# A fused decoder layer on one core: another order for the weight splits, the gated splits and the output stages between the products of the linear attention

## The chip, the core and the metric

The kernel runs on one core of a Trainium2 chip. The metric is device time in microseconds (us) of one execution. The kernel before takes 1906.4 us, the median of three runs (1906.28 to 1906.51). Smaller is better.

The engines are named as in the profile: PE is the matrix engine (TensorE), PEld its weight load, DVE the vector engine, ACT the scalar engine, POOL the GpSimd engine, SP the engine that only issues transfers here.

## What is computed

The reference takes `x` (2 x 512 x 1024) through three sublayers, each followed by a residual and a layer norm: a linear attention with decay, 32 heads of 128; a quantised product with a context; and a block-diagonal feed-forward net on permuted columns. The change touches only the first one:

```python
qkv = silu(x @ qkv_w.T)                       # 32 heads x (q, k, v) x 128
scores = (q @ k.T) * decay                    # per head, causal
attn = scores @ v                             # the blocked scan of the reference gives the same
normed = norm_w * attn * rsqrt(mean(attn**2) + eps)
out = (sigmoid(x @ gate_w.T) * normed) @ out_w.T
x = layernorm(x + out)
```

The inputs are float32. The kernel keeps that accuracy with three half-precision matmuls for each product: hi x hi, hi x lo, lo x hi, where hi is a value rounded to 16 bits and lo what the rounding left.

## The kernel before

**Groups.** The 32 heads are worked through in 16 groups of two. For group n the program makes four large products, in this order: the gates (`gate`), the queries (`q`), the keys (`k`) and the values (`v`). Each is one call of `product_pair` (line 684). A product of two heads with all 1024 tokens is done in Winograd's form of Strassen's scheme, so it is seven block products instead of eight, called p1 to p7 here and `product(i)` in the code. Each has 12 matmuls of 128x512. They run in the order 1, 7, 2, 6, 5, 4, 3 (for `q`: 1, 2, 6, 7, 5, 4, 3).

**Banks.** Three accumulator banks (0, 1, 2) serve all seven. ACT copies bank 0 into bank 1 after p1 (`seed`), ACT copies bank 2 to the buffer `p7_copy` after p7 (line 1470), and DVE adds bank 1 and `p7_copy` into bank 2 (`u3`, line 1623). p5 and p4 wait for that `u3`. DVE's `c22` (line 1626) follows p5, and p3 waits for it. The four quarters of the result then leave through ACT and DVE: for q, k and v with a `silu` of four steps (ACT sigmoid, DVE product, ACT hi, DVE lo), for the gate with one sigmoid on ACT (`gate_out`, line 1476).

**Work of the group before.** Between those block products PE also does what group n-1 still needs: `scores(i)` and `attend(i)` for its four units (two heads, two batches) and then the output projection, `out_stage`, for four token slices s = 0..3. An output slice is again a seven-product scheme of small products (3 matmuls each), cut in four stages: stage 0 holds products 1 and 7, stage 1 holds 2 and 6, stage 2 holds 5 and 4, stage 3 holds 3 (line 45). `stages(j)` names them by one number: j // 4 is the slice, j % 4 the stage. After each stage DVE adds the bank to the accumulator (`acc`, line 1718). Stage 1 waits for an ACT copy (line 1513) after stage 0, product 5 in stage 2 for an add of stage 1, stage 3 for the first add of stage 2, and product 7 of a slice for its third bank, which the add of an earlier stage set free.

**Its operands.** The left operand of the output stages comes from seven blocks of `gated_split`: blocks 0, 1, 2 are plain gated units, S1 to S4 (blocks 3, 4, 5, 6) are sums of them. `gated` (DVE, line 1698) makes a unit, `g_sum` (POOL, line 1840) a sum, and `split_block` splits it in hi (ACT, line 1508) and lo (DVE, line 1580 through a helper). `units(i)` splits a plain unit, `sums(S)` sums, `split_sum(S)` splits a sum. Stage 1 reads blocks 1 and S2, stage 2 reads S1 and block 2, stage 3 reads S4.

**Weights.** Each weight pair arrives as float32 in `raw_pair`. `part(0)` first issues four sums on POOL (`pair_sum`, lines 1818 to 1823) and then splits two blocks (ACT line 1450, DVE line 1580, 128x1024), `part(1)` splits two more, `part(2)` splits the three blocks of sums (128x1536) and starts the next load. `wo_sum` and `wo(0..2)` do the same for the output weights. For n from 1 to 8, `stash` also quantises a piece of the context.

**What sets the order.** Nothing is scheduled at run time. `main_part` (line 717) writes one list of steps; each engine walks that list and takes its own part of each step, in order, and waits on semaphores. The dictionaries passed to `product_pair` say what stands behind each block product: `"p6": [...]` is what follows p6. A step that waits holds back everything behind it on its engine. Groups 1 to 14 have the full pattern.

Of the kernel before, what the change touches and what calls it, by code (L numbers as in the profile page):

```python
# [38 lines left out]
UNITS = (0, 1, 2, 3)  # L39

G_BLOCK = {0: 0, 2: 1, 3: 2, 1: 3}
S1, S2, S3, S4 = 3, 4, 5, 6
# [674 lines left out]
def main_part(plan):  # L717
# [8 lines left out]
    n = NG - 1  # L726
# [7 lines left out]
    def split_pair(part):  # L734
        if plan.unsplit and plan.unsplit[0]["what"][0] in ("gate", "q", "k", "vt"):
            plan.split_pair(part)
            if part == 2:
                load_next()
# [61 lines left out]
    for n in range(NG):  # L800
        first, last, stashing = n == 0, n == NG - 1, 0 < n <= B * KT // 2

        def score(i):
            return lambda: plan.scores(n - 1, UNITS[i])

        def attend(i):
            return lambda: plan.attend(n - 1, UNITS[i])

        def gated(i):
            return lambda: plan.gated(n - 1, UNITS[i])  # L810

        def stages(*steps):
            return [lambda step=step: plan.out_stage(n - 1, step // 4, step % 4) for step in steps]
# [4 lines left out]
        def part(i):  # L818
            return lambda: split_pair(i)

        def gate(r):
            return lambda: plan.gate_out(r)
# [6 lines left out]
        def units(i):  # L829

            return [lambda: plan.split_unit(i)] if blocked else []

        def sums(*blocks):
            return [lambda b=b: plan.sum_units(b) for b in blocks] if blocked else []

        def split_sum(block):
            return [lambda: plan.split_sum(block)] if blocked else []

        def wo(part):
            return lambda: split_vo(part)  # L840
# [7 lines left out]
            "p4": [gate(2), part(2)],  # L848
            "p3": [gate(1), lambda: plan.add("quant_consts")],
        } if first else {  # L850
            "p1": [part(0), part(1)] + ([score(0)] if n == 1 else []) + [part(2), wo_sum],
            "p7": [attend(0), gated(0), score(1)],
            "p6": units(0) + [attend(1), gated(1), score(2)],
            "p5": [wo(0)],
            "p4": sums(S3) + [gate(0)] + split_sum(S3) + [wo(1), attend(2), gated(2), score(3)],
            "p3": [wo(2), gate(1)] + units(2),
        }, (1, 2, 7, 6, 5, 4, 3) if first else (1, 7, 2, 6, 5, 4, 3))
        gate_rest = [gate(3), gate(2)]
        product_pair(plan, "q", n, {
# [10 lines left out]
            "p4": [part(1)],  # L870
            "p3": [part(2)],
        } if last else {
            "p1": [attend(3), gated(3)] + units(3),
            "p2": sums(S2) + split_sum(S2) + stages(0) + sums(S1),
            "p6": stages(1) + split_sum(S1) + sums(S4) + gate_rest + split_sum(S4),
            "p7": stages(2) + [part(0), part(1)],
            "p3": stages(3) + [part(2)],
        }, (1, 2, 6, 7, 5, 4, 3) if not first else (1, 7, 2, 6, 5, 4, 3))
        if not first:
# [2 lines left out]
        if last:  # L882
# [4 lines left out]
            "p5": [part(1), part(2)],  # L887
        } if first else {
            "p1": stages(4) + stages(5) + ([stash] if stashing else []),
            "p7": stages(6),  # L890
            "p2": stages(7),
            "p6": [part(0)] + stages(8) + [part(1)] + stages(9),
            "p5": stages(10) + [part(2)],
            "p4": stages(11),
            "p3": [part(0)],
        })
        if not first:
            product_pair(plan, "v", n, {
                "p1": stages(12) + [part(1)],
                "p7": stages(13) + [part(2)],  # L900
                "p2": stages(14),
                "p6": stages(15) + [lambda: plan.scores(n, UNITS[0])],
            })


# [109 lines left out]
def make_plan():  # L1015
    plan = Plan()
    main_part(plan)
    final_part(plan)
    return plan
# [910 lines left out]
```

## Time and profile before

| what | value |
|---|---|
| median of three runs | 1906.4 us |
| the profiled execution, its own time | 1906.28 us |
| its span, first to last instruction | 1904.4 us |
| PE busy | 96% of the span |
| DVE busy | 76% |
| ACT busy | 49% |
| POOL busy | 33% |
| granted PE clock, mean | 0.986 |

Times in the rows are microseconds from the start of the span. A row of the timeline has start, duration, engine, line, operation, output<-inputs and shape; what stands in brackets is how long the engine had been idle and what ended that. A recorded matmul lasts 0.38 us but the next one starts 0.215 us after it, so the distance between starts is the cost, and a longer distance is a stall. DVE, ACT and POOL rows that overlap by under 0.1 us are back to back.

### The profile page before, as it was taken

To read this page: it belongs to the slowest core of one execution; us is meant where nothing else is said; L and a number is where in the kernel's file an instruction comes from. 1 tells how busy PE (TensorE), PEld (TensorE's weight loads), DVE (VectorE), ACT (ScalarE), POOL (GpSimd) and SP (SyncE) were. 2 spreads that over 40 slices of the span, in tenths; PEclk is the share of its full clock that TensorE was granted. 3 is DMA by queue.
4 is the path that set the end of the run, shared out by engine and by line. 5 is a ranking of instruction groups with operands and counts; after the bars stand their busy time and mean duration, and the time that the engine had idled before them with its cause. 6 is when DMAs were issued, how large, how long until landed. Compare 5 with 4: busy or idle time off the path is not lost.

```text
span 1904.4 us, 26014 instructions
## 1 busy us (share of the span) xinstructions
PE 1820.4 (96%) x9193; PEld 868.7 (46%) x9193; DVE 1442.3 (76%) x1988; ACT 939.1 (49%) x1394; POOL 633.6 (33%) x512
## 2 busy tenths in 40 slices
PE   7999999999999999999999999999999999998795
PEld 5344444444444544444444445444444444564321
DVE  7677877878777787878787777777777876677856
ACT  5455454555454545545454544454454545334653
POOL 3233333334342333333343423333242432111443
PEclk9999999999999999999999999999999999998998
DMA  5112223131322222231312212131302122135322
GB/s 188 47 67 89 67 89 89 66 90 45 117 62 89 83 81 80 89 89 51 103 46 84 61 56 69 54 89 55 88 34 83 53 83 61 45 97 162 96 67 78
DMA packets 117791, 149.62 MB, mean 79 GB/s; under 512 B 67232, under 2 KB 83744, under 8 KB 117280
## 3 DMA queue, kind: packets, MB, share of 16 engines
q1 hardware_dynamic: 106208, 135.29, 22.3%
q0 software_dynamic: 2560, 8.39, 1.4%
q10 hardware_dynamic: 8896, 4.28, 0.8%
q8 instruction: 76, 1.25, 0.3%
q14 instruction: 51, 0.42, 0.1%
HBM read 119.63 MB, written 12.58 MB: 69 GB/s over the span
## 4 chain that ended last, share of the span: by engine, by line
PE 77%; DVE 13%; ACT 4%; issue 4%; POOL 1%; DMA 1%; DVEq 0%; SPq 0%; POOLq 0%; ACTq 0%
PE bank L1286 17%; PE bank L1288 17%; PE bank L1287 17%; PE bank L1259 6%; PE bank L1351 4%; PE bank L1352 3%; PE bank L1353 3%; DVE gated_split L1580 3%; PE bank L1328 2%; PE bank L1330 2%; PE bank L1329 2%; DVE acc L1718 2%; PE bank L1409 2%; PE bank L1417 1%; DVE bank L1635 1%
## 5 line engine op out<-in xcount | busy, mean ns | idle before, releaser
L1286 PE MATMUL bank<-x_blocks,w_pair 128*128 128x512 f16 (+1 forms) x1820 | 679.7, 373 | 14.9 <-DVE bank L1623 7.9
L1287 PE MATMUL bank<-x_blocks,w_pair 128*128 128x512 f16 (+1 forms) x1820 | 679.4, 373 | 0.0
L1288 PE MATMUL bank<-x_blocks,w_pair 128*128 128x512 f16 (+1 forms) x1820 | 679.4, 373 | 0.0
L1818 POOL TENSOR_TENSOR sums_pair<-raw_pair 128x512 f32<-128x512 f32 x63 | 88.7, 1408 | 580.1 <-DVE w_pair L1580 417.5
L1286 PEld LDWEIGHTS bank<-x_blocks,w_pair 128*128 128x128 f16 x1820 | 178.7, 98 | 220.7 <-DVE bank L1623 15.8
L1288 PEld LDWEIGHTS bank<-x_blocks,w_pair 128*128 128x128 f16 x1820 | 178.6, 98 | 203.5 <-issue 1.0
L1287 PEld LDWEIGHTS bank<-x_blocks,w_pair 128*128 128x128 f16 x1820 | 178.6, 98 | 191.3 <-issue 0.8
L1718 DVE TENSOR_TENSOR acc<-acc,bank 128x512 f32<-128x512 f32 x320 | 207.7, 679 | 17.6 <-PE bank L1353 17.6
L1498 ACT ACTIVATE scores_split<-bank 128x512 f16<-128x512 f32 (+1 forms) x192 | 100.5, 526 | 173.7 <-DVE bank L1681 142.0
L1580 DVE SCALAR_TENSOR_TENSOR w_pair<-raw_pair,w_pair 128x1024 f16<-128x1024 f32 x126 | 157.8, 1271 | 35.3 <-ACT w_pair L1450 35.3
L1844 POOL TENSOR_TENSOR ssq<-ssq,sig 128x512 f32<-128x512 f32 x64 | 82.8, 1294 | 293.7 <-ACT sig L1504 293.4
L1351 PE MATMUL bank<-w_vo,gated_split 128*128 128x512 f16 x392 | 149.0, 380 | 4.6 <-DVE acc L1718 3.8
L1352 PE MATMUL bank<-w_vo,gated_split 128*128 128x512 f16 x392 | 148.6, 379 | 0.0
L1353 PE MATMUL bank<-w_vo,gated_split 128*128 128x512 f16 x392 | 148.6, 379 | 0.0
L1635 DVE SCALAR_TENSOR_TENSOR bank<-bank,sig 128x512 f32<-128x512 f32 x145 | 100.5, 693 | 56.4 <-ACT sig L1486 56.3
L1486 ACT ACTIVATE sig<-bank 128x512 f32<-128x512 f32 x145 | 85.6, 591 | 94.6 <-PE bank L1288 94.6
L1450 ACT ACTIVATE w_pair<-raw_pair 128x1024 f16<-128x1024 f32 x126 | 129.2, 1049 | 0.0
L1580 DVE SCALAR_TENSOR_TENSOR scores_split<-bank,scores_split 128x512 f16<-128x512 f32 (+1 forms) x206 | 118.5, 601 | 13.3 <-ACT scores_split L1491 9.3
L1259 PE MATMUL bank<-q_units,k_units 128*128 128x512 f16 (+3 forms) x768 | 116.4, 302 | 5.1 <-DVE k_units L1580 3.1
L1580 DVE SCALAR_TENSOR_TENSOR w_pair<-sums_pair,w_pair 128x1536 f16<-128x1536 f32 x63 | 110.6, 1756 | 4.6 <-ACT w_pair L1450 2.9
L1681 DVE TENSOR_TENSOR bank<-bank,decay_sb 128x512 f32<-128x512 f32 (+3 forms) x256 | 113.5, 489 | 0.4
L1486 ACT ACTIVATE sig<-p_copy 128x512 f32<-128x512 f32 x47 | 29.6, 629 | 144.2 <-DVE p_copy L1626 144.2
(207 smaller groups left out, 2635.3 us busy)
## 6 DMA issues: line engine op xcount, KB each, us to landing
raw_pair<-w_qk SPq DMA_DIRECT2D x32, 1024.0 KB, 5.1
raw_pair<-w_gate SPq DMA_DIRECT2D x16, 1024.0 KB, 4.9
raw_pair<-w_out SPq DMA_DIRECT2D x16, 1024.0 KB, 4.9
raw_pair<-w_vt SPq DMA_DIRECT2D x15, 1024.0 KB, 4.9
decay_sb<-decay SPq DMA_DIRECT2D x32, 256.0 KB, 5.2
raw_pair<-ctx_in SPq DMA_DIRECT2D x8, 1024.0 KB, 4.8
acc<-x_t SPq DMA_DIRECT2D x4, 1024.0 KB, 11.2
ctx<-raw_pair SPq DMA_DIRECT2D x8, 512.0 KB, 3.4
```

What stands on the lines that cost most here:

```text
L1259: last = pe.matmul(out, a, b, start=m == 1, stop=m == n)
L1286: pe.matmul(out, w_hi, x_hi, start=unmet and k == 0, stop=False, skip_group_check=halves or not fresh)
L1287: pe.matmul(out, w_hi, x_lo, start=False, stop=False, skip_group_check=halves or not fresh)
L1288: mm = pe.matmul(out, w_lo, x_hi, start=False, stop=k == QT - 1, skip_group_check=halves or not fresh)
L1351: pe.matmul(out, g_hi, w_hi, start=fresh, stop=False, skip_group_check=not fresh)
L1352: pe.matmul(out, g_hi, w_lo, start=False, stop=False, skip_group_check=not fresh)
L1353: pe.matmul(out, g_lo, w_hi, start=False, stop=True, skip_group_check=not fresh).then_inc(sem["out_mm"])
L1450: act.activation(hi, src, ACT.Copy, scale=W_SCALE).then_inc(sem["w_hi"])
L1486: act.activation(c.sig32[st["gi"]][:, :], src, ACT.Sigmoid, scale=st["sign"] / W_SCALE).then_inc(sem["sig"])
L1580: return dve.scalar_tensor_tensor(out=lo, in0=src, scalar=scale, in1=hi, op0=ALU.mult, op1=ALU.subtract)
L1635: dve.scalar_tensor_tensor(out=src, in0=src, scalar=st["sign"] / W_SCALE, in1=c.sig32[st["gi"]][:, :], op0=ALU.mult, op1=ALU.mult).then_in ...
L1718: dve.tensor_tensor(dst, dst, bank, ALU.add).then_inc(sem["acc"])
```

## The change

Only the lists between the block products change: what is computed, with which instructions and how many of each, stays as it was. The lists of `gate`, `q`, `k` and `v` for groups 1 to 14 are written in another order; the gate product of group 15 shares the list of the others, without the sums and unit splits, which are empty there.

```diff
--- before.py
+++ after.py
@@ -848,12 +848,13 @@
             "p4": [gate(2), part(2)],
             "p3": [gate(1), lambda: plan.add("quant_consts")],
         } if first else {
-            "p1": [part(0), part(1)] + ([score(0)] if n == 1 else []) + [part(2), wo_sum],
-            "p7": [attend(0), gated(0), score(1)],
-            "p6": units(0) + [attend(1), gated(1), score(2)],
+            "p1": [part(0), part(1)],
+            "p7": ([score(0)] if n == 1 else []) + [attend(0), gated(0), score(1)],
+            "p2": units(0),
+            "p6": [part(2), attend(1), gated(1), gate(0), score(2), wo_sum],
             "p5": [wo(0)],
-            "p4": sums(S3) + [gate(0)] + split_sum(S3) + [wo(1), attend(2), gated(2), score(3)],
-            "p3": [wo(2), gate(1)] + units(2),
+            "p4": sums(S3) + [wo(1), attend(2), gated(2), score(3), wo(2)],
+            "p3": [gate(1)] + split_sum(S3),
         }, (1, 2, 7, 6, 5, 4, 3) if first else (1, 7, 2, 6, 5, 4, 3))
         gate_rest = [gate(3), gate(2)]
         product_pair(plan, "q", n, {
@@ -870,10 +871,10 @@
             "p4": [part(1)],
             "p3": [part(2)],
         } if last else {
-            "p1": [attend(3), gated(3)] + units(3),
-            "p2": sums(S2) + split_sum(S2) + stages(0) + sums(S1),
-            "p6": stages(1) + split_sum(S1) + sums(S4) + gate_rest + split_sum(S4),
-            "p7": stages(2) + [part(0), part(1)],
+            "p1": [attend(3), gated(3)] + units(2) + gate_rest,
+            "p2": sums(S1) + stages(0) + split_sum(S1) + units(3) + sums(S2, S4) + split_sum(S2) + [part(0)],
+            "p7": stages(1) + [part(1)] + split_sum(S4),
+            "p5": stages(2),
             "p3": stages(3) + [part(2)],
         }, (1, 2, 6, 7, 5, 4, 3) if not first else (1, 7, 2, 6, 5, 4, 3))
         if not first:
@@ -887,19 +888,16 @@
             "p5": [part(1), part(2)],
         } if first else {
             "p1": stages(4) + stages(5) + ([stash] if stashing else []),
-            "p7": stages(6),
+            "p7": stages(6) + [part(0)],
             "p2": stages(7),
-            "p6": [part(0)] + stages(8) + [part(1)] + stages(9),
-            "p5": stages(10) + [part(2)],
-            "p4": stages(11),
-            "p3": [part(0)],
+            "p6": [part(1), part(2)] + stages(8),
+            "p3": stages(9) + [part(0)],
         })
         if not first:
             product_pair(plan, "v", n, {
-                "p1": stages(12) + [part(1)],
-                "p7": stages(13) + [part(2)],
-                "p2": stages(14),
-                "p6": stages(15) + [lambda: plan.scores(n, UNITS[0])],
+            "p7": stages(10) + stages(11) + [part(1)] + stages(12) + stages(13) + [part(2)],
+            "p2": stages(14),
+            "p6": [lambda: plan.scores(n, UNITS[0])] + stages(15),
             })
```

Two places show what that makes of the queues. In both the line numbers of the changed kernel are two lower.

The first is DVE in the `q` product of one middle group, from `gated` of unit 3 to the two adds after `u3`. `k_units` and `gated32` hold the gated units in float32 there, `w_pair<-raw_pair` is `part(0)` or `part(1)` of the next weight pair, and `bank2<-bank1,p7_copy` is `u3`. Before:

```order
L1698 SCALAR_TENSOR_TENSOR k_units<-bank7,norm_w_sb,gate_units 128x512
L1580 SCALAR_TENSOR_TENSOR gated_split<-k_units,gated_split 128x512
L1635 SCALAR_TENSOR_TENSOR bank0<-bank0,sig32_0 128x512
L1580 SCALAR_TENSOR_TENSOR q_units<-bank0,q_units 128x2x256
L1580 SCALAR_TENSOR_TENSOR gated_split<-gated32,gated_split 128x512
L1718 TENSOR_TENSOR acc1<-acc1,bank5 128x512
L1718 TENSOR_TENSOR acc0<-acc0,bank3 128x512
L1718 TENSOR_TENSOR acc1<-acc1,bank4 128x512
L1580 SCALAR_TENSOR_TENSOR gated_split<-k_units,gated_split 128x512 x2
L1623 TENSOR_TENSOR bank2<-bank1,p7_copy 128x512
```

and with the change:

```order
L1696 SCALAR_TENSOR_TENSOR k_units<-bank7,norm_w_sb,gate_units 128x512
L1578 SCALAR_TENSOR_TENSOR gated_split<-k_units,gated_split 128x512
L1633 SCALAR_TENSOR_TENSOR bank0<-bank0,sig32_0 128x512
L1578 SCALAR_TENSOR_TENSOR q_units<-bank0,q_units 128x2x256
L1716 TENSOR_TENSOR acc1<-acc1,bank3 128x512
L1578 SCALAR_TENSOR_TENSOR gated_split<-k_units,gated_split 128x512 x2
L1578 SCALAR_TENSOR_TENSOR gated_split<-gated32,gated_split 128x512
L1578 SCALAR_TENSOR_TENSOR w_pair<-raw_pair,w_pair 128x1024
L1621 TENSOR_TENSOR bank2<-bank1,p7_copy 128x512
L1716 TENSOR_TENSOR acc0<-acc0,bank5 128x512
L1716 TENSOR_TENSOR acc1<-acc1,bank6 128x512
```

Before, three splits and three adds stood between the `silu` of the first quarter and `u3`; now it is one add, three splits in a row and the weight split `part(0)`. The two adds of stage 1 have moved behind `u3`.

The second is PE in the `v` product, from the last block product before the output stages. Before, each stage stood alone between block products (here stage 0 of slice 3, in banks 4 and 6, and the first matmuls of p7 behind it):

```order
L1288 MATMUL bank0<-x_blocks,w_pair 128x512
L1351 MATMUL bank4<-w_vo,gated_split 128x512
L1352 MATMUL bank4<-w_vo,gated_split 128x512
L1353 MATMUL bank4<-w_vo,gated_split 128x512
L1351 MATMUL bank6<-w_vo,gated_split 128x512
L1352 MATMUL bank6<-w_vo,gated_split 128x512
L1353 MATMUL bank6<-w_vo,gated_split 128x512
L1286 MATMUL bank2<-x_blocks,w_pair 128x512
```

Now the second product of stage 2 of slice 2 (bank 5), its stage 3 (bank 4) and the two products of stage 0 of slice 3 (bank 6, then bank 4) follow each other:

```order
L1349 MATMUL bank5<-w_vo,gated_split 128x512
L1350 MATMUL bank5<-w_vo,gated_split 128x512
L1351 MATMUL bank5<-w_vo,gated_split 128x512
L1349 MATMUL bank4<-w_vo,gated_split 128x512
L1350 MATMUL bank4<-w_vo,gated_split 128x512
L1351 MATMUL bank4<-w_vo,gated_split 128x512
L1349 MATMUL bank6<-w_vo,gated_split 128x512
L1350 MATMUL bank6<-w_vo,gated_split 128x512
L1351 MATMUL bank6<-w_vo,gated_split 128x512
L1349 MATMUL bank4<-w_vo,gated_split 128x512
L1350 MATMUL bank4<-w_vo,gated_split 128x512
L1351 MATMUL bank4<-w_vo,gated_split 128x512
```

So stages 2 and 3 of slice 2 and stages 0 and 1 of slice 3 now run with no block product between them.

## Rows read from the trace of the kernel before

**Rows 1.** The page, part 1: busy time, share and instructions of each engine.
```profile
PE 1820.4 (96%) x9193; PEld 868.7 (46%) x9193; DVE 1442.3 (76%) x1988; ACT 939.1 (49%) x1394; POOL 633.6 (33%) x512
```

**Rows 2.** Windows: length, busy us (instructions) of PE, PEld, DVE, ACT, POOL; PE clock; DMA.
```profile
1412.32:1517.46 105.14, 104.38 (x516) 49.04 (x517) 80.31 (x111) 51.29 (x79) 36.55 (x29) 1.00 0.22 66
150.36:1622.60 1472.24, 1461.70 (x7226) 686.74 (x7227) 1139.10 (x1554) 734.75 (x1098) 503.08 (x386) 1.00 0.24 74
```

**Rows 3.** Waits of PE and PEld in 150 to 1623: us in total, times, longest.
```profile
PE bank L1286 <- DVE bank L1623: 6.2, 14, 0.6
PE bank L1351 <- DVE acc L1718: 3.8, 14, 0.3
...
PEld bank L1351 <- ACT bank L1513: 14.5, 28, 0.5
```

**Rows 4.** Timeline of PE around three of the four stalls of a period.
```profile
990.75 0.38 PE L1353 MATMUL bank<-w_vo,gated_split 128*128 128x512 f16 x1
991.58 0.39 PE L1286 MATMUL bank<-x_blocks,w_pair 128*128 128x512 f16 x1 [0.44 <-DVE bank L1623]
...
898.51 0.38 PE L1353 MATMUL bank<-w_vo,gated_split 128*128 128x512 f16 x1
898.92 0.39 PE L1351 MATMUL bank<-w_vo,gated_split 128*128 128x512 f16 x1
...
918.99 0.38 PE L1288 MATMUL bank<-x_blocks,w_pair 128*128 128x512 f16 x1
919.64 0.39 PE L1351 MATMUL bank<-w_vo,gated_split 128*128 128x512 f16 x1 [0.27 <-DVE acc L1718]
```

**Rows 5.** Timeline of DVE: a split alone, the `q` product before `u3`, an add.
```profile
968.88 0.68 DVE L1580 SCALAR_TENSOR_TENSOR gated_split<-gated,gated_split 128x512 f16<-128x512 f32 x1
...
984.50 0.69 DVE L1580 SCALAR_TENSOR_TENSOR q_units<-bank,q_units 128x512 f16<-128x512 f32 x1 [0.66 <-ACT q_units L1491]
...
988.03 1.20 DVE L1580 SCALAR_TENSOR_TENSOR gated_split<-k_units,gated_split 128x512 f16<-128x512 f32 x1
989.15 1.75 DVE L1580 SCALAR_TENSOR_TENSOR gated_split<-k_units,gated_split 128x512 f16<-128x512 f32 x1
990.83 0.69 DVE L1623 TENSOR_TENSOR bank<-bank,p_copy 128x512 f32<-128x512 f32 x1
...
918.90 1.28 DVE L1718 TENSOR_TENSOR acc<-acc,bank 128x512 f32<-128x512 f32 x2
```

**Rows 6.** Timeline of POOL in the same stretch.
```profile
980.18 1.27 POOL L1844 TENSOR_TENSOR ssq<-ssq,sig 128x512 f32<-128x512 f32 x1 [7.17 <-ACT sig L1504]
...
987.41 1.27 POOL L1819 TENSOR_TENSOR raw_pair<-raw_pair 128x512 f32<-128x512 f32 x1
988.76 1.60 POOL L1821 TENSOR_TENSOR sums_pair<-raw_pair 128x512 f32<-128x512 f32 x1
990.43 1.60 POOL L1823 TENSOR_TENSOR sums_pair<-raw_pair,sums_pair 128x512 f32<-128x512 f32 x1
```

**Rows 7.** Timeline: a weight split on DVE, and the POOL instruction it met.
```profile
926.62 1.57 DVE L1580 SCALAR_TENSOR_TENSOR w_pair<-raw_pair,w_pair 128x1024 f16<-128x1024 f32 x1 [0.25 <-ACT w_pair L1450]
...
925.85 1.27 POOL L1823 TENSOR_TENSOR sums_pair<-raw_pair,sums_pair 128x512 f32<-128x512 f32 x1
```

**Rows 8.** Timeline of ACT: the copy after p7.
```profile
989.88 0.60 ACT L1470 ACTIVATE p_copy<-bank 128x512 f32<-128x512 f32 x1 [2.34 <-PE bank L1288]
```

**Rows 9.** A group of DVE by form in 150 to 1622: busy us, mean ns, idle before.
```profile
L1580 DVE SCALAR_TENSOR_TENSOR w_vo<-raw_pair,w_vo 128x1024 f16<-128x1024 f32 x28 | 34.1, 1219 | 1.4 <-ACT w_vo L1456 0.2
```

**Rows 10.** Windows around two pauses of PE; columns as in rows 2.
```profile
76.80:80.10 3.30, 1.06 (x6) 0.36 (x5) 2.62 (x3) 1.60 (x2) 0.32 (x1) 1.00 0.00 0
80.20:83.50 3.30, 3.30 (x10) 1.18 (x8) 0.81 (x2) 1.18 (x2) 3.22 (x3) 0.50 0.82 277
...
107.50:110.80 3.30, 2.46 (x12) 0.91 (x10) 3.30 (x8) 1.79 (x4) 0.00 (x0) 1.00 0.00 0
111.00:114.30 3.30, 3.16 (x23) 2.01 (x24) 2.40 (x3) 2.04 (x3) 0.47 (x1) 1.00 0.00 0
```

## The prediction, made before the changed kernel was run

> **What bounds the kernel now.** I read the shares first. PE is busy 96% of the span [rows 1], and in the main part it is nearly all there is: one period of four large products takes 105.14 us, 104.38 of them with PE busy at full clock, and the fourteen periods take 1472.24 us, 1461.70 busy [rows 2]. So this change, which keeps every instruction, can gain only what PE loses between instructions, and loses whatever it adds there. The second view is the waits of PE and of its weight load [rows 3]: three causes, each a multiple of 14. The third is the timeline at those places [rows 4], where the distance of starts less the usual 0.215 us gives each stall:
>
> - before p5 of `q`, waiting for `u3`: 991.58 - 990.75 - 0.215 = 0.61 us;
> - before stage 1, waiting for ACT's copy after stage 0: 898.92 - 898.51 - 0.215 = 0.19 us, twice a period (28 waits);
> - before stage 2 of slice 2 in `k`, waiting for an add: 919.64 - 918.99 - 0.215 = 0.43 us.
>
> That is 1.42 us a period, 14 x 1.42 = 20 us in all. 1.1% is the most the change can win in the fourteen periods. The same instructions need about 105.14 - 1.42 = 103.7 us of PE.
>
> **The change, part by part.** I go through it by the waits of PE.
>
> *The `gate` product.* PE's order is the same as before, and PE does not wait there now. Moved are `part(2)`, `wo_sum`, `gate(0)` and the splits of block 0 and S3. `u3` comes behind the split of block 0, which is done before p6 ends; `part(2)` is now behind `u3`, and its weights are first needed in `q`. `wo_sum` starts about 11 us later on POOL and its splits still end before the third unit's square. I cost this at 0; cover is the 10 us or so between each result and the product that reads it.
>
> *The `q` product, the large term.* Now p7 is followed by stage 2 (six matmuls, 6 x 0.215 = 1.30 us) and then p5; stage 1 stands ahead of p7. With the change p7 is followed by stage 1, also 1.30 us, and then p5; stage 2 goes behind p5. So p5 could start at 990.75 + 0.215 - 1.30 = 989.67 on the clock of [rows 4], and p7 ends at about 988.4. What must happen before is `u3` on DVE, and DVE is in order. The queue ahead of it now holds, behind the `silu` and one add, three gated splits and one 128x1024 weight split.
>
> What such a split costs depends on POOL. Alone it takes 0.68 us. In the stretch before `u3` two of them took 1.20 and 1.75 us [rows 5], and POOL was working all through it [rows 6]. The ends line up: POOL ends at 988.68 and the split at 989.23; POOL's next, though recorded from 988.76, ends at 990.36, that is 1.13 after the split; the second split ends at 990.90, 0.54 after that. They take turns: a split ends 0.55 us after the POOL instruction that it met, and POOL's next ends 1.13 us after the split. The weight split does the same: it ends at 928.19, 1.07 us after POOL's 927.12, and takes 1.57 us [rows 7] where one alone takes 1.22 [rows 9].
>
> Now the chain with the change, on the same clock. POOL starts at 980.18 [rows 6] with the squares' sum, then three `g_sum` (1.27 us each, 0.14 between those that depend on each other, and one turn lost to the split of block 1) up to about 985.9, then the four `pair_sum` instructions at once, since `part(0)` is now issued here. DVE's last step of the `silu` starts at 984.50 now [rows 5], and at about 984.1 with the change, as its first one no longer waits behind a slow split; then one add to 985.4. From there:
>
> - first split: POOL's last `g_sum` ends at 985.9, the split at 986.45;
> - POOL 987.6, second split 988.15;
> - POOL 989.25, third split 989.8 (it is the one that stage 1's second product waits for, so PE pauses there first);
> - POOL 990.95, weight split 992.0 (+1.07);
> - `u3`, 0.69 us, to 992.7; p5 at about 992.75.
>
> The stall is 992.75 - 989.67 = 3.1 us in place of 0.61: +2.45 us a period (I take +2.4), 14 x 2.4 = +34 us. The bounds: if DVE were free when ACT's copy ends, the stall would be 0.2 + 0.60 (copy, [rows 8]) + 0.70 + 0.1 - 1.30 = 0.3 us, so -0.3 a period. If one POOL instruction more came in between it would be 4.4, +3.8 a period. I take the middle one, because each of its turns is measured in exactly this stretch.
>
> What is late next: stage 1's two adds stand behind `u3`, but stage 2 needs them only after p5 (2.6 us), and `part(1)` and the split of S4 are needed 8 us or more later. The copy of p7 meets nothing new on ACT. In return the gate's two late quarters leave earlier, for which nobody waits now.
>
> *The `k` product.* Slice 1 keeps stages 0 and 1 together, so that 0.19 stays. Stage 1 of slice 2 moves behind p3, so its 0.19 goes (p5, p4 and p3 cover the copy), and stage 2 of slice 2 moves behind p7 of `v`, so its 0.43 goes: -0.62. `part(0)` to `part(2)` come up to 5 us earlier, ahead of the `silu` of the first quarter. Where the load of that pair lands only after p7 (groups 1 to 8), ACT and DVE wait for it, but p2 still runs then, so the `silu` is not held. `u3` and `c22` come out a few tenths ahead of p5 and p3 by my count; I cost that at 0, and if that cover is gone it is 0.2 to 0.5 us a period.
>
> *The `v` product.* Stages 2, 3 of slice 2 and 0, 1 of slice 3 now touch. Stage 3 waits for the first add of stage 2: three matmuls' end (0.17 us after the next start), DVE 0.68 us, two hand-overs, less the 0.65 us of product 4: 0.3 us. Product 7 of slice 3 waits in the same way for stage 3's add, which sets its bank free: 0.25 us. [Rows 5] shows the pair of adds and [rows 4] the 0.06 us from the end of the first add, 919.58, to PE. The copy before stage 1 then is nearly hidden: 0.05. Together +0.6. SP's loads and the turning transfers stay in their order; the scores of the next group come 0.65 us earlier but still wait for the same transfer.
>
> *Smaller ones.* -0.62 + 0.6 is 0 within what I can tell. Group 1 has its first scores behind p7 in place of ahead of it; they wait for the same `k_units`, so 0.
>
> *The clock.* The long pause may cost twice. A stretch with PE busy 1.06 of 3.30 us was followed by one at half clock (0.50, 1.2 GHz in place of 2.4); one with 2.46 of 3.30 busy was not [rows 10]. The new pause has about 3.68 us with 0.65 us of matmuls inside. That is nearer to the first. But the fall comes at instants of its own, and a pause that such an instant cuts in the middle looks like two short ones. I take 8 or 9 periods of 14. A stretch at 0.50 lasts some 3.4 us and PE gets half of its work done in it: 1.7 us each, 14 us in all. The bounds are 0 and 24.
>
> The sum against the execution's own time: 1906.28 + 34 + 0 + 14 = 1954; the median of the runs is 0.1 us above that execution, so it stands for both. I say 1953.
>
> **A rule weighed against the rows.** The `silu` of the quarter that sits in `p7_copy` reads two operands from SBUF, and in the trace before POOL was idle whenever it ran, so no row shows it in company. With the change it meets `pair_sum` in `k`.
>
> The Trainium skill (SBUF — State Buffer, Who interferes with whom) says that a DVE instruction with two SBUF inputs contends with a GpSimd instruction that reads SBUF, and that the one that comes first holds the port to its end. By that rule these two steps would each take some 0.6 us longer. The gated splits agree with it, with 1.20 and 1.75 us against 0.68. Without the rule `k` costs nothing more; with it 1.2 us eat into the slack before p7 of `v`, which I count at some 2 us, so nothing either, but there is less left, up to 0.3 us a period, 4 us in all.
>
> **The rivals.**
>
> 1. *The turns with POOL, but no fall of the clock.* For it: the clock held at 1.00 through all fourteen periods with four short stalls in each [rows 2], and the new pause is broken by three matmuls. 1906 + 34 = 1940, from 1930 to 1944.
> 2. *The queue is shorter than I think.* If the splits get in one behind the other before POOL takes its turn, they need 3 x 0.68 + 1.22 = 3.3 us after 986, so `u3` ends at 990.2 and the stall is 0.6 to 1.5 us. Against it: the two splits in a row that the rows show did not. 0 to +0.9 a period, the rest at 0: 1906 to 1919, and up to 1930 with a few falls of the clock.
> 3. *Faster.* The mechanism is the same place with the other sign: POOL is finished with its sums before DVE comes to the splits, so `part(0)` is done before p7's copy and `u3` waits only for that copy: stall 0.3 in place of 0.61, and 1.42 a period becomes 0.3 + 0.19 + 0.6 = 1.09. 14 x -0.33 = -5 us: 1901. It decides when `u3` can start before 990.4. Against it: eight POOL instructions of 1.27 us from 980.18 on end at 990.3 at the earliest, without any turn for DVE.
> 4. *It does nothing,* the old and new stalls weigh the same: needs `u3` to end at about 990.3. Little speaks for it.
>
> **How the numbers follow.** The forecast, turns and some falls of the clock, 1944 to 1973: 0.60. Rival 1: 0.14. Rival 2: 0.09 beyond no change. More than 1973 (all periods fall and a further stall in `k`): 0.03. Together slower 0.86. Rival 3: 0.10. Within 0.2% (3.8 us, about what a measurement of this kernel can tell from none): 0.04. The range from 1912 to 1973 leaves out the faster cases, no change, a part of rival 2 and the top, some 0.19. The forecast's own range is 1944 to 1973.
>
> **What would show it.** In `q`, PE should wait before p5 for `u3` (line 1621 now) some 2 us, and before that some 0.7 us inside stage 1 for a gated split; three gated splits of 1.2 to 1.75 us and a weight split of 1.7 to 2.3 us should stand ahead of `u3`, each ending 0.55 or 1.07 us after a POOL instruction. In `v` there should be two waits of about 0.3 us for `acc`; the wait for an add in `k` should be gone. The granted clock of a middle period should be under 1.00 in about half of them, and all periods should last 107.5 or 109.3 us. I am wrong if `u3` starts before 991 on that clock (then the turns did not happen), if the periods are at 107.5 throughout (no fall), or if a third long wait shows up in `k`.

## The result, and the profile after

The changed kernel takes 1959.2 us, the median of four runs (1957.16 to 1963.73); the kernel before took 1906.34 in four runs (1904.57 to 1906.51). The ratio is 1.0283, with a 95% interval of 1.0263 to 1.0303: 2.8% slower. The profiled execution took 1958.68 us, its span is 1956.8 us, and its mean granted clock is 0.976 in place of 0.986. Line numbers of the changed kernel are two lower than those of before.

The page, part 1, answers to [rows 1]:

```profile
PE 1842.7 (94%) x9193; PEld 873.1 (45%) x9193; DVE 1473.4 (75%) x1988; ACT 946.7 (48%) x1394; POOL 691.1 (35%) x512
```

The instruction counts are the same. PE is busy 22.3 us longer with the same 9193 matmuls, and the rest of the 52.4 us of span is idle time. DVE needs 31.1 us and POOL 57.5 us more for the same work: each slows the other more often than before.

Two windows, each from one p5 of `q` to the next, answer to the first of [rows 2]. Columns: length, busy us (instructions) of PE, PEld, DVE, ACT, POOL; PE clock; DMA.

```profile
1023.98:1133.06 109.08, 106.23 (x516) 49.54 (x517) 82.28 (x111) 51.70 (x78) 40.12 (x29) 0.98 0.21 63
1460.33:1567.73 107.40, 104.54 (x517) 49.12 (x517) 82.22 (x111) 51.70 (x78) 40.12 (x29) 1.00 0.22 64
```

A period at full clock takes 107.40 us where one before took 105.14: +2.26. The others take 109.08, and PE's busy time is 1.69 us longer in them: a stretch at half clock. Twelve of the thirteen distances between the fourteen starts of p5 are 108.8 to 109.1 us; only the last is 107.40.

The waits of PE and PEld (total us, times, longest) from 150 to 1622, beside [rows 3]:

```profile
PE bank L1284 <- DVE bank L1621: 27.6, 14, 2.0
PE bank L1349 <- issue: 7.7, 13, 0.6
...
PEld bank L1349 <- DVE acc L1716: 16.9, 27, 0.6
```

`u3` is now waited for 27.6 us in place of 6.2, and a wait inside the output stages of about 0.6 us is new. The wait of PE for `acc` is gone from PE's list, but PEld has 27 short ones: two a period. What they are, the timeline shows, here around p5 of `q` and then in `v` (beside [rows 4]):

```profile
1019.83 0.38 PE L1349 MATMUL bank<-w_vo,gated_split 128*128 128x512 f16 x1
...
1020.26 0.38 PE L1351 MATMUL bank<-w_vo,gated_split 128*128 128x512 f16 x1
1021.21 0.38 PE L1349 MATMUL bank<-w_vo,gated_split 128*128 128x512 f16 x1 [0.57 <-issue]
...
1021.64 0.38 PE L1351 MATMUL bank<-w_vo,gated_split 128*128 128x512 f16 x1
1023.98 0.39 PE L1284 MATMUL bank<-x_blocks,w_pair 128*128 128x512 f16 x1 [1.97 <-DVE bank L1621]
...
1068.70 0.38 PE L1351 MATMUL bank<-w_vo,gated_split 128*128 128x512 f16 x1
1069.22 0.39 PE L1349 MATMUL bank<-w_vo,gated_split 128*128 128x512 f16 x1
```

By distances of starts less 0.215: inside stage 1, 1021.21 - 1020.26 - 0.215 = 0.73 (0.76 or 0.77 in the thirteen other periods); before p5, 1023.98 - 1021.64 - 0.215 = 2.13; in `v`, 1069.22 - 1068.70 - 0.215 = 0.30, and the same once more 1.6 us earlier. With the 0.19 before stage 1 of slice 1 a period waits 3.68 us (3.65 in this one) where it waited 1.42.

And this is why `u3` is late. DVE first, then POOL, beside [rows 5, 6]:

```profile
1016.75 1.01 DVE L1578 SCALAR_TENSOR_TENSOR gated_split<-k_units,gated_split 128x512 f16<-128x512 f32 x1
...
1017.68 1.75 DVE L1578 SCALAR_TENSOR_TENSOR gated_split<-k_units,gated_split 128x512 f16<-128x512 f32 x1
1019.36 1.75 DVE L1578 SCALAR_TENSOR_TENSOR gated_split<-gated,gated_split 128x512 f16<-128x512 f32 x1
...
1021.03 2.29 DVE L1578 SCALAR_TENSOR_TENSOR w_pair<-raw_pair,w_pair 128x1024 f16<-128x1024 f32 x1
1023.24 0.69 DVE L1621 TENSOR_TENSOR bank<-bank,p_copy 128x512 f32<-128x512 f32 x1
...
1015.94 1.27 POOL L1838 TENSOR_TENSOR k_units<-k_units,gated 128x512 f32<-128x512 f32 x1
1017.18 1.71 POOL L1816 TENSOR_TENSOR sums_pair<-raw_pair 128x512 f32<-128x512 f32 x1
1018.84 1.71 POOL L1817 TENSOR_TENSOR raw_pair<-raw_pair 128x512 f32<-128x512 f32 x1
1020.63 1.60 POOL L1819 TENSOR_TENSOR sums_pair<-raw_pair 128x512 f32<-128x512 f32 x1
1022.31 2.13 POOL L1821 TENSOR_TENSOR sums_pair<-raw_pair,sums_pair 128x512 f32<-128x512 f32 x1
```

Read the ends in order of time: POOL 1017.21, split 1017.76, POOL 1018.89, split 1019.43, POOL 1020.55, split 1021.11, POOL 1022.23, weight split 1023.32. Each gated split ends 0.54 to 0.56 us after a POOL instruction, the weight split 1.09 after, and each POOL instruction 1.12 or 1.13 after a split. Then `u3`, which reads a bank, takes 0.69 us although POOL is still busy, and p5 starts 0.05 us after its end.

The clock, beside [rows 10], in windows with the columns from above:

```profile
1023.60:1024.90 1.30, 0.92 (x5) 0.45 (x6) 1.30 (x3) 0.00 (x0) 0.84 (x1) 0.99 0.00 0
1024.90:1028.30 3.40, 3.40 (x10) 1.20 (x9) 1.95 (x3) 0.00 (x0) 0.00 (x0) 0.50 0.00 0
...
1461.25:1464.65 3.40, 3.40 (x17) 1.52 (x16) 2.71 (x5) 0.63 (x1) 0.00 (x0) 1.00 0.00 0
```

0.9 us after p5 has started, 3.4 us run at 0.50 (1.2 GHz in place of 2.4), though PE is busy throughout. In the one period that was spared, the stretch at the same distance from p5 (which starts at 1460.33) runs at 1.00. Such a stretch goes with 13 of the 14 pauses. It does not begin at the same place each time: 0.60 us before the start of p5 in the first period, then later by 0.1 to 0.5 us each time, 1.31 us after it in the twelfth; the thirteenth pause is the one spared, and in the last it begins 0.13 us before p5.

Does it add up? (3.68 - 1.42) x 14 = 31.6 us of waits and 13 x 1.69 = 22 us of clock: 53.6, less 1.7 because the first 130 us have one stretch at half clock where they had two. That is 51.9, against 52.4 us more of span.

### The profile page after: what moved, and what is told of

Its sections match the earlier page's. It is cut to its first block, busy times and chain, and to the rows that moved or that the text cites. A ratio compares the mean times of both kernels' runs of the same rounds, so it can differ in the third digit from the quotient of the medians.

```text
span 1956.8 us, 26014 instructions
## 1 busy us (share of the span) xinstructions
PE 1842.7 (94%) x9193; PEld 873.1 (45%) x9193; DVE 1473.4 (75%) x1988; ACT 946.7 (48%) x1394; POOL 691.1 (35%) x512
## 4 chain that ended last, share of the span: by engine, by line
PE 64%; DVE 13%; issue 11%; POOL 7%; ACT 4%; DMA 1%; POOLq 0%; SPq 0%; DVEq 0%; ACTq 0%
PE bank L1284 15%; PE bank L1286 14%; PE bank L1285 14%; PE bank L1349 4%; PE bank L1257 3%; PE bank L1351 3%; PE bank L1350 3%; DVE gated_split L1578 3%; POOL ssq L1842 3%; DVE w_pair L1578 2%; PE bank L1407 2%; PE bank L1415 1%; DVE acc L1716 1%; POOL gated L1838 1%; PE bank L1328 1%
## 5 line engine op out<-in xcount | busy, mean ns | idle before, releaser
L1284 PE MATMUL bank<-x_blocks,w_pair 128*128 128x512 f16 (+1 forms) x1820 | 686.8, 377 | 37.7 <-DVE bank L1621 29.2
L1285 PE MATMUL bank<-x_blocks,w_pair 128*128 128x512 f16 (+1 forms) x1820 | 686.7, 377 | 0.0
L1286 PE MATMUL bank<-x_blocks,w_pair 128*128 128x512 f16 (+1 forms) x1820 | 686.6, 377 | 0.0
L1578 DVE SCALAR_TENSOR_TENSOR w_pair<-raw_pair,w_pair 128x1024 f16<-128x1024 f32 x126 | 170.2, 1361 | 34.8 <-ACT w_pair L1448 34.8
```

Source lines behind the costliest of these rows:

```text
L1284: pe.matmul(out, w_hi, x_hi, start=unmet and k == 0, stop=False, skip_group_check=halves or not fresh)
L1285: pe.matmul(out, w_hi, x_lo, start=False, stop=False, skip_group_check=halves or not fresh)
L1286: mm = pe.matmul(out, w_lo, x_hi, start=False, stop=k == QT - 1, skip_group_check=halves or not fresh)
L1578: return dve.scalar_tensor_tensor(out=lo, in0=src, scalar=scale, in1=hi, op0=ALU.mult, op1=ALU.subtract)
```

## The experiments

All ratios are to the kernel before, run on the same chip in the same rounds.

| run | us, median | ratio (95%) |
|---|---|---|
| e1, weights behind `u3` | 1922.55 | 1.0087 (1.0070 to 1.0103) |
| e2, pause filled | 1939.66 | 1.0176 (1.0159 to 1.0193) |
| e3, only `k` and `v` | 1905.83 | 0.9996 (0.9986 to 1.0005) |
| e4, before and one split moved | 1957.76 | 1.0264 (1.0249 to 1.0280) |
| e5, POOL waits for `u3` | 1948.31 | 1.0217 (1.0200 to 1.0234) |
| e8, POOL's sums small | 1905.12 | 0.9989 (0.9980 to 0.9998) |
| e7, a longer period | 1966.90 | 1.0320 (1.0304 to 1.0335) |
| e6, three steps placed anew | 1920.31 | 1.0072 (1.0058 to 1.0085) |
| e10, stage 2 later | 1947.36 | 1.0215 (1.0201 to 1.0229) |

**Only the `k` and `v` lists (e3).** `gate` and `q` as before, `k` and `v` as changed.

> The lists of k and v from the changed kernel, those of gate and q from the kernel before. My sum: the stall before u3 in q is 0.61 again, k and v give -0.62 + 0.60, so 1906, within 2 us; no fall of the clock in the middle. Rival theory (the new neighbours in v, or the earlier splits in k, are a good part of the loss): 1915 to 1930.

1905.83 us over ten runs, as expected. The stalls of a middle period are 0.60, 0.19 and twice 0.30, 1.4 in all as before. Waits of PE (line numbers are three lower than before's):

```profile
PE bank L1283 <- DVE bank L1620: 5.8, 13, 0.6
```

So `k` and `v` together cost nothing, and the whole loss is in `gate` and `q`.

**One weight split alone (e4).** The kernel before, with this in `q`:

```diff
-            "p6": stages(1) + split_sum(S1) + sums(S4) + gate_rest + split_sum(S4),
-            "p7": stages(2) + [part(0), part(1)],
+            "p6": stages(1) + split_sum(S1) + sums(S4) + gate_rest + split_sum(S4) + [part(0)],
+            "p7": stages(2) + [part(1)],
```

> The kernel before with one edit: part(0) of q moved from behind u3 to ahead of p7. The weight split then waits for POOL's fourth pair_sum, which ended at 992.03 in the profile before, and ends 1.07 us later at 993.1; u3 to 993.8, p5 waits 2.9 us in place of 0.61: +2.3 a period, 107.4 us, +32 us, and the pause is in one piece. If the clock falls in most periods as with the change, +1.69 each: 1955; in none, 1938. If a weight split ahead of u3 costs only its own 1.22 us: +17, 1923.

1957.76 us, near the 1955 expected: 50.1 us above the kernel before of the same rounds (1907.62), where the whole change cost 52.9. One step is enough for nearly all of the loss. The wait for `u3` in the fourteen periods is six times that of [rows 3]:

```profile
PE bank L1286 <- DVE bank L1623: 37.0, 14, 2.7
```

The stall at p5 is 2.81 us in place of 0.61; 14 x 2.2 = 31, and 13 falls of the clock, 22. On top of this step, the other moves in `q` and `gate` (the order of stages 1 and 2, of the sums, of `gate_rest`) add some 3 us. That does not make them free without it: e1 below takes this one step back and keeps 15 us of loss.

**Is it the length of DVE's queue, or POOL's company? (e8)** The changed kernel, but the four `pair_sum` instructions that `q` issues work on 4 columns in place of 512. The rest of these sums is left out. DVE's queue ahead of `u3` is as long as with the change.

```diff
+            if st["small"]:
+                a11, a12, a21, a22, s2, s3, s4 = (x[:, 0:4] for x in (a11, a12, a21, a22, s2, s3, s4))
```

> The changed kernel with the four pair_sum instructions of q cut to 4 columns in place of 512 (so the sums of the k weights are left out, and k is computed from stale ones); DVE's, ACT's and PE's queues are as with the change, nothing waits for anything new. This takes POOL's company away without the later waits of the run that held POOL back. My theory: the first split still meets a g_sum, the others take 0.68 and the weight split 1.22 us, p5 waits 0.3 us, nothing is late behind u3, the clock stays up: period 104.8 us, 1902. Rival theory (DVE's longer queue alone makes u3 late): p5 waits over 1 us, above 1915.

1905.12 us over ten runs, 3 us above the 1902 expected and 2.5 below the kernel before of the same rounds. DVE in the same stretch, and PE's waits:

```profile
986.11 1.64 DVE L1578 SCALAR_TENSOR_TENSOR gated_split<-k_units,gated_split 128x512 f16<-128x512 f32 x2
987.67 0.68 DVE L1578 SCALAR_TENSOR_TENSOR gated_split<-gated,gated_split 128x512 f16<-128x512 f32 x1
988.27 1.21 DVE L1578 SCALAR_TENSOR_TENSOR w_pair<-raw_pair,w_pair 128x1024 f16<-128x1024 f32 x1
990.09 0.70 DVE L1621 TENSOR_TENSOR bank<-bank,p_copy 128x512 f32<-128x512 f32 x1 [0.60 <-ACT p_copy L1468]
...
PE bank L1284 <- DVE bank L1621: 3.1, 14, 0.6
```

The same three splits and the weight split take 3.4 us in place of 6.6, DVE is idle for 0.60 us before `u3` because ACT's copy is the later one, and the stall at p5 is 0.36 us. The queue alone is harmless. It is the company of POOL that makes `u3` late. The next run, which keeps the sums whole and moves them in time, shows the same at p5.

**POOL's sums later (e5).** The changed kernel, but in `q` POOL's four sums wait until `u3` is done:

```diff
+            until(pool, sem, st["hold"])
             pool.tensor_tensor(s3, a11, a21, ALU.add)
```

> The changed kernel, with the four pair_sum instructions of POOL in q made to wait for u3; DVE's queue is the same as with the change, with all four splits ahead of u3. My theory: only the first gated split still meets a POOL instruction; the others take 0.68 and the weight split 1.22 us, all are done before the copy of p7, stage 1 does not wait and p5 waits 0.3 us. Period 103.7 + 0.3 + 0.19 + 0.60 = 104.8, time 1901 to 1902, faster than both kernels. Rival theory (it is the length of DVE's queue, not the company of POOL): three gated splits and one weight split still end late, p5 waits over 1 us, time above 1915.

Far off: 1948.31 us. At p5 it did what it should (0.36 us, and no wait inside stage 1), but two causes took its place:

```profile
PE bank L1349 <- DVE acc L1716: 22.3, 27, 1.1
PE bank L1284 <- DVE p_copy L1624: 10.3, 14, 1.0
```

The timeline of ACT and then of DVE after `u3` shows how they begin:

```profile
910.29 1.06 ACT L1448 ACTIVATE w_pair<-raw_pair 128x1024 f16<-128x1024 f32 x1 [3.55 <-POOL raw_pair L1818]
...
911.38 1.25 DVE L1578 SCALAR_TENSOR_TENSOR w_pair<-raw_pair,w_pair 128x1024 f16<-128x1024 f32 x1 [2.66 <-ACT w_pair L1448]
912.55 1.75 DVE L1578 SCALAR_TENSOR_TENSOR gated_split<-k_units,gated_split 128x512 f16<-128x512 f32 x1
914.23 0.68 DVE L1624 TENSOR_TENSOR p_copy<-bank,p_copy 128x512 f32<-128x512 f32 x1
```

`part(1)` stands on ACT and DVE ahead of `c22` and splits what POOL's second sum writes. ACT waits 3.55 us for that sum and DVE 2.66 us for ACT, with `c22` (line 1624) behind them. So `c22` is late and p3 waits 0.88 us; stage 3 then waits 0.77, and product 7 and stage 1 of the next slice 1.22 and 0.36. A period waits 4.2 us, more than with the change: (4.2 - 1.42) x 14 = 39 of the 41 us of loss. It is lost without the clock: this kernel has no stretch at half clock in the middle, though it waits more than the changed one, in pieces of at most 1.22 us. Delaying a producer is only worth something if the consumer in an ordered queue moves with it.

**So move the consumer (e1).** The changed kernel, with

```diff
-            "p2": sums(S1) + stages(0) + split_sum(S1) + units(3) + sums(S2, S4) + split_sum(S2) + [part(0)],
-            "p7": stages(1) + [part(1)] + split_sum(S4),
+            "p2": sums(S1) + stages(0) + split_sum(S1) + units(3) + sums(S2, S4) + split_sum(S2),
+            "p7": stages(1) + [part(0), part(1)] + split_sum(S4),
```

> The changed kernel with part(0) of the q product moved from ahead of p6 back to behind u3; POOL's queue is the same as with the change. My theory (splits and POOL take turns ahead of u3): the weight split (2.29 us in the profile after) leaves the queue, u3 ends about when the third gated split allows, p5 waits 0 to 0.2 us in place of 2.13, the 0.70 us inside stage 1 stay, the clock stays at 1.00 in the middle. Period 103.7 + 0.70 + 0.19 + 0.60 = 105.2 us, time about 1907. The rival theory (the three gated splits in a row are the cost, the weight split finds POOL free anyway): only its 1.22 us leave, p5 still waits 0.9 us, period 106.1, about 1920.

1922.55 us: 37 of the 53 us come back, fewer than expected. The time lies near the rival's 1920, but not for its reason: there is no wait at p5, where the rival had 0.9 us, and the clock holds. The 0.75 us inside stage 1 of slice 0 has stayed, and further on, at stages 0 and 1 of slice 1, there are waits of 0.75 and 0.36 us where one of 0.19 was. A period waits 2.46 us, 14 x (2.46 - 1.42) = 14.6 of the 15.3 us of loss. PE, then DVE:

```profile
1015.61 0.39 PE L1349 MATMUL bank<-w_vo,gated_split 128*128 128x512 f16 x1 [0.59 <-DVE acc L1716]
...
1016.63 0.39 PE L1349 MATMUL bank<-w_vo,gated_split 128*128 128x512 f16 x1 [0.20 <-ACT bank L1511]
...
1014.26 0.69 DVE L1578 SCALAR_TENSOR_TENSOR q_units<-bank,q_units 128x512 f16<-128x512 f32 x1 [0.66 <-ACT q_units L1489]
1014.87 0.68 DVE L1716 TENSOR_TENSOR acc<-acc,bank 128x512 f32<-128x512 f32 x1
```

The add that product 7 waits for ends at 1015.55, and PE starts 0.06 later. It stands behind two `silu`s, in each of which DVE idles 0.66 us between its two steps. DVE had come to them late, with both weight splits and the split of S4 behind `u3`. So some of what was taken from in front of `u3` was waited for behind it.

**Does the pause lower the clock? (e2)** The changed kernel, with nine matmuls of 128x512 into a free bank between stage 1 and p5:

```diff
+            "p7": stages(1) + [lambda: plan.add("filler", gated=plan.g_unit[3])] + [part(1)] + split_sum(S4),
+            for _ in range(9):
+                pe.matmul(c.banks[7][:, :], c.xb[:, 0, 0, 0, 0:P], c.xb[:, 0, 0, 0, :], start=True, stop=True)
```

> The changed kernel with nine matmuls of 128x512 added between stage 1 and p5 of q in groups 1 to 14 (into the attention's bank, their result is not used): 1.94 us of PE work in the pause of 2.13 us that is there in any case. If the pause is what lowers the clock, all periods keep 1.00 and last 107.4 us, as the one undisturbed period of the profile after: 1959 - 13 x 1.69 = 1937. If the falls of the clock come from something else, nothing changes: 1959. If the added matmuls are on the path, up to 14 x 1.94 = 27 us more.

1939.66 us, near the 1937 of the first case and far from the others. One window over nearly all periods, and one period:

```profile
112.00:1600.00 1488.00, 1475.11 (x7268) 691.99 (x7266) 1159.19 (x1536) 734.87 (x1087) 567.48 (x390) 1.00 0.23 72
904.98:1012.39 107.41, 106.49 (x525) 49.94 (x526) 84.89 (x113) 54.05 (x79) 41.16 (x29) 1.00 0.26 79
```

The useful work waits as long as before (a period is 107.41 us, against 107.40 for the undisturbed one of the changed kernel), and the clock stays at 1.00. The loss against the kernel before of the same rounds is 32.4 us in place of 52.9. So 20 us of it were the clock's, and the pause was their cause. Matmuls whose result nobody uses made the kernel faster.

**Why 13 of 14? (e7)** The changed kernel, with five such matmuls (1.08 us) behind p4 of `k` in each period, far from the pause.

```diff
+             "p4": [lambda: plan.add("filler", gated=plan.g_unit[3])] if blocked else [],
```

> The changed kernel with five matmuls (1.08 us) added after p4 of k in groups 1 to 14, far from any wait; the pause before p5 of q stays as it is. Theory A (whether the clock falls depends on where the pause lies in time; with the change the falls came 109.22 us apart and the periods were 109.1 long, so the pause stayed at the same place): with periods of 108.5 and 110.2 it drifts and the clock falls in 6 to 10 of 14, so 1937 + 15 + 8 x 1.69 = 1966. Theory B (each such pause lowers the clock): 14 falls, 1975.

1966.90 us. The pause is unchanged (0.76 and 2.13 in the timeline), but now only every second period has a stretch at half clock, 7 of 14. Two neighbouring periods:

```profile
1028.61:1138.58 109.97, 107.11 (x522) 49.96 (x522) 82.47 (x111) 51.92 (x78) 40.14 (x29) 0.99 0.20 63
1138.58:1247.06 108.48, 105.62 (x522) 49.59 (x522) 82.39 (x111) 51.93 (x78) 40.13 (x29) 1.00 0.21 64
```

Theory B falls: whether the same pause is followed by a fall depends on when it comes. In the changed kernel the stretches begin 109.2 us apart and the periods are 109.1 us long, so pause and fall keep nearly in step. Here the stretches begin 218.5 us apart. But 109.2 us is not a spacing that the falls always keep: across the one spared pause of the changed kernel the distance is 215.0 us, and so it is across spared pauses in e4 and e10. What the traces have in common is the place of a fall against its pause: in the changed kernel, e4, e7 and e10 there are 42 falls in the fourteen periods, and each begins between 0.60 us before and 1.32 us after the end of a wait of over 2 us. Where 109.2 us after a fall would have lain outside that stretch, the pause was spared. What sets these moments stays open. The loss is 59.3 us against the kernel before of the same rounds, 6.4 more than with the change, where 14 x 1.08 less 6 x 1.69 makes 5; the rest I cannot place.

**Can the waits of before be lowered? (e6, e10)** e6 is e3 with the split of S4 moved behind `u3`, and in `v` a block product between stages 2 and 3 of slice 2:

```diff
-            "p6": stages(1) + split_sum(S1) + sums(S4) + gate_rest + split_sum(S4),
-            "p7": stages(2) + [part(0), part(1)],
+            "p6": stages(1) + split_sum(S1) + sums(S4) + gate_rest,
+            "p7": stages(2) + split_sum(S4) + [part(0), part(1)],
...
-            "p7": stages(10) + stages(11) + [part(1)] + stages(12) + stages(13) + [part(2)],
+            "p1": stages(10),
+            "p7": stages(11) + [part(1)] + stages(12) + stages(13) + [part(2)],
```

> A version meant to beat both: gate and q as before but with the split of S4 behind u3, k of the changed kernel, v of the changed kernel with stage 2 of slice 2 moved ahead of p7. Stalls by my sum: p5 of q 0.28 (copy and u3 alone against 1.30), stage 1 of slice 1 0.19, product 7 of slice 3 0.25 to 0.3, so 0.75 in place of 1.42: -0.65 a period, 1897. If the split of S4 does not hold u3 (it was the copy all the time): 1902. If it makes stage 3 late: 1906 or more.

e10 is the kernel before with one stage moved in `k`:

```diff
-            "p5": stages(10) + [part(2)],
-            "p4": stages(11),
-            "p3": [part(0)],
+            "p5": [part(2)],
+            "p4": stages(10),
+            "p3": stages(11) + [part(0)],
```

> The kernel before with one step moved: in k, stage 2 of slice 2 stands behind p4 in place of p5, and stage 3 behind p3 in place of p4. Theory A (the 0.43 us before that stage is DVE's add, which is late only by tenths): the add is done when p4 ends, 2.6 us later, the stall goes and nothing takes its place, since both steps keep a block product ahead of them: 14 x -0.43 = -6 us, 1900 us. Theory B (DVE's queue in k is full, as the run with both moves in v showed: whatever waits there earlier or later shifts the wait, not its sum): a wait of the same size turns up at stage 0 of slice 3 in v or at p1 of v, 1906 us within 2 us.

Both failed, at 1920.31 and 1947.36 us. In e6 the stall at p5 fell to 0.36 as meant. But with the split of S4 behind `u3`, stages 0 and 1 of slice 1 wait 0.29 and 0.36 us where e3 had one wait of 0.19, and PE then waits for an add in `v`:

```profile
1042.84 0.39 PE L1349 MATMUL bank<-w_vo,gated_split 128*128 128x512 f16 x1 [0.56 <-DVE acc L1716]
...
1040.90 0.69 DVE L1578 SCALAR_TENSOR_TENSOR k_units<-bank,k_units 128x512 f16<-128x512 f32 x1 [0.66 <-ACT k_units L1489]
1041.51 1.28 DVE L1716 TENSOR_TENSOR acc<-acc,bank 128x512 f32<-128x512 f32 x2
```

0.73 us here, 1.35 to 2.24 us in groups 1 to 8, in which DVE also quantises the context. A period waits 2.0 us here and 2.7 to 3.9 in those groups, where it was 1.42. In e10 the same at stage 3, PE and then DVE:

```profile
943.73 0.39 PE L1351 MATMUL bank<-w_vo,gated_split 128*128 128x512 f16 x1 [2.08 <-DVE acc L1718]
...
937.98 0.69 DVE L1580 SCALAR_TENSOR_TENSOR k_units<-p_copy,k_units 128x512 f16<-128x512 f32 x1 [0.69 <-ACT k_units L1491]
939.36 1.76 DVE L1580 SCALAR_TENSOR_TENSOR w_pair<-sums_pair,w_pair 128x1536 f16<-128x1536 f32 x1 [0.68 <-ACT w_pair L1450]
...
942.38 0.69 DVE L1580 SCALAR_TENSOR_TENSOR k_units<-bank,k_units 128x512 f16<-128x512 f32 x1 [0.66 <-ACT k_units L1491]
942.99 1.28 DVE L1718 TENSOR_TENSOR acc<-acc,bank 128x512 f32<-128x512 f32 x2
```

Stage 2 went one block product later, but its adds went behind a split of the weight sums and the `silu` of another quarter: the first of them ends 0.06 us before stage 3 starts, and that stage waits 2.25 us. The 0.43 us of [rows 4] is gone, so a period is +1.82, 14 x 1.82 = 25 us. Again the clock adds to it: of the 13 distances between its p5 starts, 8 are 108.6 or 108.7 us and 5 are 107.0 or 107.1. With one more after the last, 9 x 1.69 = 15 us, and 25 + 15 is nearly the 41 us of loss. Neither of my two theories had this; e10 was expected at 1900 or 1906. In e1, e6 and e10 alike, an add that PE needs stands behind `silu`s in which DVE itself waits for ACT. None of these versions beats the kernel before.

## Why the prediction was right, and where it was off

The direction, the place and both causes (the turns with POOL, the clock) were as forecast, and 1959.2 us is 6 us above the 1953 that I gave. How many pauses the clock follows was not: that term came out 8 us larger, and the term for `q` 2 us smaller, so the closeness of the sum is in small part luck.

- **The term for `q`, predicted +2.4, measured +2.25 us in the period shown and +2.28 in the others, 32 us in all for 34.** From the last `g_sum`'s end to p5 the chain of turns took 1023.98 - 1017.21 = 6.77 us, predicted 992.75 - 985.9 = 6.85. The rest of the difference is that this `g_sum` ended 2.62 us ahead of stage 1, where I had 2.47. e8 shows that the turns with POOL are the cause, e4 that the moved weight split is enough for them. Rival 2 (the splits run back to back) falls with the splits above, rival 3 with `u3` starting at 1023.24: p5 free of waits would have started at 1019.83 + 1.30 = 1021.1.
- **The clock, predicted 8 or 9 falls and 14 us, measured 13 and 22 us.** This is the step that failed. The price of one was right (1.7 against 1.69) and so was the cause (e2), so rival 1 falls. The count was wrong: I treated the fourteen pauses as independent chances, but the periods are equally long, so a pause stands to the next fall nearly as the last one did (0.1 to 0.2 us of drift a period, after the first few). Twelve in a row met it. e7 shows that timing decides, with the same pauses and 7 falls. I had named 109.3 us as the period with a fall and did not ask what a fixed period does to the chances.
- **`k`, predicted -0.62: so it is.** Neither its waits for `acc` nor the 0.19 of slice 2 appear. The Trainium skill (SBUF — State Buffer, Who interferes with whom) gave the rule that an instruction of DVE with two SBUF inputs contends with one of POOL that reads SBUF; on `p7_copy` in `k` the trace agrees in the main. DVE, then POOL:

```profile
1056.07 1.24 DVE L1633 SCALAR_TENSOR_TENSOR p_copy<-p_copy,sig 128x512 f32<-128x512 f32 x1 [0.70 <-ACT sig L1484]
1058.00 0.98 DVE L1578 SCALAR_TENSOR_TENSOR k_units<-p_copy,k_units 128x512 f16<-128x512 f32 x1 [0.70 <-ACT k_units L1489]
1058.90 0.69 DVE L1633 SCALAR_TENSOR_TENSOR bank<-bank,sig 128x512 f32<-128x512 f32 x1
...
1055.48 1.28 POOL L1817 TENSOR_TENSOR raw_pair<-raw_pair 128x512 f32<-128x512 f32 x1
1056.83 1.59 POOL L1819 TENSOR_TENSOR sums_pair<-raw_pair 128x512 f32<-128x512 f32 x1
```

  The first step is 0.55 us longer than 0.69 and the second 0.29; I had 0.6 for each. They end 0.55 and 0.56 us after the POOL instruction that they met, like the gated splits. PE does not wait, as the margin I had counted at 2 us held. The third row reads a bank and is not longer.
- **`v`, predicted +0.6: 0.30 and 0.30.** The copy before stage 1 is hidden. With `k` it makes 0, as e3 confirms to 0.1%.
- **`gate`, predicted 0:** no wait of PE in it. In group 1 the scores' new place shifted waits without changing their sum by more than a few us.

## What to carry to other kernels

Price a vector instruction by what GpSimd does at that moment, not by its mean: the same four splits ahead of a result that TensorE waited for took 3.4 us with GpSimd's sums made small and 6.6 us beside them. In queues that are walked in order, ask of a moved step what it delays and also what it now stands behind: in e1, e5, e6 and e10 a freed result was paid for with a later one, mostly behind steps in which the vector engine itself waits. Price a pause of TensorE twice, as idle time and as clock, and in a periodic loop do not count the falls as independent chances, but keep the range from none to all.

## What the runs showed of the hardware

- DVE and POOL can alternate strictly. A 128x512 split with two SBUF operands went from 0.68 to 1.75 us, one of 128x1024 from 1.22 to 2.29, and POOL's sums from 1.27 to between 1.60 and 2.13. Instructions of DVE that read a bank (`u3` 0.69, adds 0.67 or 0.68) kept their time beside POOL.
- A fall of the clock can come after PE has resumed: 0.9 us after p5 in the rows above, and in 42 falls of four kernels between 0.60 us before and 1.32 us after the end of a wait of over 2 us. It then lasts 3.4 us at 0.50 although PE is busy throughout, and costs 1.69 us.
- The same pause of 2.13 us was followed by it in 13 of 14 periods at a period of 109.1 us, and in 7 of 14 when a period was 1.08 us longer. Filled with matmuls it was never followed by it, and the shorter waits of e1 and e5 (up to 0.76 and 1.22 us) were not either. A single wait of 2.25 us (e10) was followed by it in 9 of 14.
